# Routing in 28 pieces between tiles, and pick counts in other PSUM banks

### Which function is being tuned?

```python
scores = sigmoid(x @ router_w)                      # (T, 32)
scores_grouped = (scores + router_bias).reshape(T, 8, 4)
group_scores = top_k(scores_grouped, 2)[0].sum(-1)
masked = where(group not in top 4 of group_scores, 0, scores_grouped)
top_k_index = top_k(masked, 8)[1]
tkw = take(scores, top_k_index); tkw = 2.5 * tkw / tkw.sum(-1)
sort_idx = argsort(top_k_index.reshape(-1))         # picks in the order of experts
xs = repeat(x, 8)[sort_idx]
down = ragged FFN of xs: (silu(xs @ w_gate) * (xs @ w_up)) @ w_down
out = x + sum of down * tkw over the 8 picks + shared FFN of x
```

### Which lines change?

The routing on VectorE is divided into 28 pieces instead of 20: the scores into four, the groups into three, the counts into two, and each numbering pass is a piece of its own. A memset of the table of group comparisons falls away, since the diagonal is written by the comparisons too (the threshold moves by one). The largest picks, unchanged, stand before tiles 9 to 16 instead of 6 to 13, the weights before tile 16. TensorE counts in banks 2, 3 and 4 only: three matmuls behind tile 16, with no wait for a tile's hidden layer, and the fourth one tile later, when VectorE has copied bank 4. TensorE no longer waits behind the count for all copies. GpSimd starts to scatter the slot table four pairs of tiles later, so that it ends with shared tile 61.

```diff
--- before.py
+++ after.py
@@ -45,8 +45,8 @@
 EXP_C = [1.0, 1 / 2, 1 / 6, 1 / 24, 1 / 120, 1 / 720, 1 / 5040]
 TAKEN = -3.0e38
 
-ROUTE_STEPS = 20
-COUNT_TILE = 14
+ROUTE_STEPS = 28
+COUNT_TILE = 16
 COUNT_PAIR = COUNT_TILE // 2
 assert NT % 2 == 0 and NT <= MT - 1 and IB * H == CH
 
@@ -478,6 +478,7 @@
 
             first = ROUTE_STEPS // 2 + 1
             half = TT // 2
+            assert first == half - 1
             add_rows(0, 1, 0)
             with pool.Fori(1, first) as it:
                 for n in range(2):
@@ -500,9 +501,6 @@
                     pool.indirect_dma_start(out=slots[:, :], out_offset=bass.IndirectOffsetOnAxis(ap=stage_rows[:, k:k + 1].bitcast(U32), axis=0),
                                             in_=stage_picks[:, 2 * k:2 * k + 2], in_offset=None).then_inc(s_slot_st, 16)
 
-            with pool.Fori(0, half - 1 - first) as i:
-                for n in range(2):
-                    shared_step(i + first, n, 0, lambda: place(i, n))
             for n in range(2):
                 place(half - 1 - first, n)
                 added(half - 1, n)
@@ -516,9 +514,6 @@
             with pool.Fori(half + 1 - first, half) as i:
                 for n in range(2):
                     shared_step(i + first, n, 1, lambda: place(i, n))
-            with pool.Fori(first + half, SHT // 2 - 1) as it:
-                for n in range(2):
-                    shared_step(it, n, 1)
 
             pool.wait_ge(s_slot_st, 16 * TOPK * TT)
             load_idx_g(0, SHT)
@@ -987,19 +982,24 @@
                 link(v.tensor_scalar(wide(1), wide(0), -LOG2E, MAGIC, ALU.mult, ALU.add))
                 link(v.tensor_scalar(wide(1), wide(1), MAGIC, None, ALU.subtract))
                 link(v.scalar_tensor_tensor(wide(2), wide(1), -LN2_HI, wide(0), ALU.mult, ALU.subtract))
+
+            def scores_2():
+
                 link(v.scalar_tensor_tensor(wide(2), wide(1), -LN2_LO, wide(2), ALU.mult, ALU.add))
                 link(v.tensor_scalar(wide(3), wide(2), EXP_C[-1], None, ALU.mult))
-
-            def scores_2():
-
-                for coef in EXP_C[-2::-1]:
+                for coef in EXP_C[-2:-5:-1]:
+                    link(v.scalar_tensor_tensor(wide(3), wide(3), coef, wide(2), ALU.add, ALU.mult))
+
+            def scores_3():
+
+                for coef in EXP_C[-5::-1]:
                     link(v.scalar_tensor_tensor(wide(3), wide(3), coef, wide(2), ALU.add, ALU.mult))
                 link(v.tensor_scalar(wide(4).bitcast(I32), wide(1), 127.0, 2.0 ** 23, ALU.add, ALU.mult))
-
-            def scores_3():
-
                 link(v.scalar_tensor_tensor(wide(3), wide(3), 1.0, wide(4), ALU.add, ALU.mult))
                 link(v.tensor_scalar(wide(3), wide(3), 1.0, None, ALU.add))
+
+            def scores_4():
+
                 link(v.reciprocal(wide(0), wide(3)))
 
             def groups_1():
@@ -1015,23 +1015,22 @@
                 link(v.tensor_tensor(q4(3, 2), q4(2, 1), q4(2, 3), ALU.max))
                 link(v.tensor_tensor(q4(3, 1), q4(3, 1), q4(3, 2), ALU.max))
                 link(v.tensor_tensor(q4(2, 3), q4(3, 0), q4(3, 1), ALU.add))
-                link(v.memset(scr[:, 3:5, :], 0.0))
+
+            pairs = scr[:, 3:5, :].rearrange("p a (i g o) -> p (a i) g o", g=G, o=G)
 
             def groups_2():
 
                 gs = q4(2, 3).rearrange("p (i g) -> p i g", g=G)
-                pairs = scr[:, 3:5, :].rearrange("p a (i g o) -> p (a i) g o", g=G, o=G)
                 for o in range(G):
                     if o > 0:
-                        last = v.tensor_tensor(pairs[:, :, 0:o, o], gs[:, :, o].unsqueeze(2).to_broadcast([P, TT, o]), gs[:, :, 0:o], ALU.is_gt)
-                    if o < G - 1:
-                        last = v.tensor_tensor(pairs[:, :, o + 1:G, o], gs[:, :, o].unsqueeze(2).to_broadcast([P, TT, G - 1 - o]), gs[:, :, o + 1:G], ALU.is_ge)
+                        v.tensor_tensor(pairs[:, :, 0:o, o], gs[:, :, o].unsqueeze(2).to_broadcast([P, TT, o]), gs[:, :, 0:o], ALU.is_gt)
+                    last = v.tensor_tensor(pairs[:, :, o:G, o], gs[:, :, o].unsqueeze(2).to_broadcast([P, TT, G - o]), gs[:, :, o:G], ALU.is_ge)
                 link(last)
+
+            def groups_3():
+
                 link(v.tensor_reduce(q4(2, 0), pairs, AX_X, ALU.add))
-                link(v.tensor_scalar(q4(2, 1), q4(2, 0), TOPG - 0.5, None, ALU.is_lt))
-
-            def groups_3():
-
+                link(v.tensor_scalar(q4(2, 1), q4(2, 0), TOPG + 0.5, None, ALU.is_lt))
                 keep = q4(2, 1).unsqueeze(2).to_broadcast([P, TT * G, EG])
                 link(v.tensor_tensor(wide(3).rearrange("p (q m) -> p q m", m=EG), four, keep, ALU.mult))
                 link(v.tensor_scalar(wide(3), wide(3), 0.0, None, ALU.add))
@@ -1063,20 +1062,23 @@
                 link(v.memset(wide(3), 1.0))
                 link(v.memset(tte(3)[:, :, 0:1], 0.0))
 
-            def counts():
+            def counts_1():
+
+                v.wait_ge(s_count, 3)
+                v.tensor_copy(wide(2)[:, 0:512], bank[4][:]).then_inc(s_counted, 1)
+
+            def counts_2():
 
                 v.wait_ge(s_count, 4)
-                for c in range(2):
-                    last = v.tensor_copy(wide(2)[:, 512 * c:512 * c + 512], bank[4 + c][:])
-                link(last)
+                v.tensor_copy(wide(2)[:, 512:1024], bank[4][:]).then_inc(s_counted, 1)
+                v.wait_ge(s_counted, 2)
                 for c in range(2):
                     last = v.tensor_tensor(wide(0)[:, 512 * c:512 * c + 512], bank[2 + c][:], wide(2)[:, 512 * c:512 * c + 512], ALU.subtract)
                 last.then_inc(s_counted, 1)
-                v.wait_ge(s_counted, 1)
+                v.wait_ge(s_counted, 3)
+                link(v.tensor_tensor_scan(wide(2), wide(3), wide(2), 0.0, ALU.mult, ALU.add))
 
             def places_1():
-
-                link(v.tensor_tensor_scan(wide(2), wide(3), wide(2), 0.0, ALU.mult, ALU.add))
 
                 link(v.tensor_scalar(ei[:], eti(2)[:, :, TT - 1], float(P - 1), None, ALU.add))
                 link(v.tensor_scalar(ei[:], ei[:], 7, None, ALU.logical_shift_right))
@@ -1092,10 +1094,10 @@
                 link(v.tensor_scalar(pairs_i[:, 1:2], pairs_i[:, 0:1], 1, None, ALU.subtract))
                 link(v.tensor_scalar(pairs_i[:, 2:3], pairs_i[:, 0:1], SHT // 2, None, ALU.subtract))
 
-            def places_2():
-
                 link(v.tensor_tensor(wide(0), wide(0), wide(2), ALU.add))
                 link(v.tensor_tensor(eti(0), eti(0), ef[:, 6, :].unsqueeze(2).to_broadcast([P, E, TT]), ALU.add))
+
+            def places_2():
 
                 link(v.tensor_tensor_scan(wide(2), wide(3), wide(4), 0.0, ALU.mult, ALU.add))
                 link(v.tensor_tensor(wide(2), wide(2), wide(4), ALU.mult))
@@ -1147,29 +1149,24 @@
             step_dve(TT + 10)
             groups = TT // 8
             tile(0, 0, behind_hid=lambda: split_lo(2, range(PARTS), 0))
-            scores_1()
-            scores_2()
-            tile(0, 1)
-            scores_3()
-            tile(0, 2)
-            groups_1()
-            tile(0, 3)
-            groups_2()
-            tile(0, 4)
-            groups_3()
+            for t, piece in enumerate((scores_1, scores_2, scores_3, scores_4, groups_1, groups_2, groups_3)):
+                piece()
+                tile(0, t + 1)
             for f in range(8):
-                tile(0, 5 + f)
                 largest(f * groups, groups)
-            tile(0, COUNT_TILE - 1)
+                tile(0, 8 + f)
             weights()
             tile(0, COUNT_TILE)
-            counts()
+            counts_1()
+            tile(0, COUNT_TILE + 1)
+            counts_2()
+            tile(0, COUNT_TILE + 2)
             places_1()
-            tile(0, COUNT_TILE + 1)
+            tile(0, COUNT_TILE + 3)
             places_2()
-            for k in range(0, TOPK, 2):
-                tile(0, COUNT_TILE + 2 + k // 2)
-                numbered((k, k + 1))
+            for k in range(TOPK):
+                tile(0, COUNT_TILE + 4 + k)
+                numbered((k,))
             tile(0, ROUTE_STEPS)
             tables()
             tile(0, ROUTE_STEPS + 1)
@@ -1277,11 +1274,12 @@
             def count_picks():
 
                 pe.wait_ge(s_sel, 1)
-                pe.wait_ge(s_hlo, COUNT_TILE + 1)
-                for n, m in ((2, tri), (4, ones)):
-                    for c in range(2):
-                        pe.matmul(bank[n + c][:], m[:], sel_e[:, 512 * c:512 * c + 512], start=True, stop=True).then_inc(s_count, 1)
+                for n, m, c in ((2, tri, 0), (3, tri, 1), (4, ones, 0)):
+                    pe.matmul(bank[n][:], m[:], sel_e[:, 512 * c:512 * c + 512], start=True, stop=True).then_inc(s_count, 1)
+
+            def count_picks_rest():
                 pe.wait_ge(s_counted, 1)
+                pe.matmul(bank[4][:], ones[:], sel_e[:, 512:1024], start=True, stop=True).then_inc(s_count, 1)
 
```

(1 more changed line is left out.)

### What does the profiler show before the change?

One profiled execution on the slowest core, in us unless ns is written; L12 is line 12 of the kernel. 1 busy time (PEld: TensorE's weight loads), 2 busy tenths in 40 slices (PEclk: granted clock), 3 DMA queues, 4 the chain that ended last, 5 costly groups with the idle time before them and its releaser, 6 DMA issues.

```text
span 6203.7 us, 98330 instructions
## 1 busy us (share of the span) xinstructions
PE 6014.7 (97%) x26931; PEld 4976.4 (80%) x26933; DVE 4071.0 (66%) x8906; ACT 2020.1 (33%) x3511; POOL 3055.3 (49%) x2744
## 2 busy tenths in 40 slices
PE   5998899999999999999999999999999999999999
PEld 3887677878878888888888888888888888878887
DVE  7885778655556656676666666666676666676564
ACT  6774211222223223232322222223233333243222
POOL 6772001655145555555555555555555555555554
PEclk9999999999999999999999999999999999999999
DMA  3444422433355545576555555555576757577443
GB/s 122 165 152 136 108 61 50 91 78 65 65 102 104 106 65 107 104 145 106 107 104 107 103 108 105 106 105 106 105 147 114 138 111 140 103 152 138 65 65 61
DMA packets 310790, 655.01 MB, mean 106 GB/s; under 512 B 88447, under 2 KB 121217, under 8 KB 310721
## 3 DMA queue, kind: packets, MB, share of 16 engines
q0 software_dynamic: 155296, 322.67, 31.5%
q1 hardware_dynamic: 155424, 331.54, 22.2%
HBM read 441.39 MB, written 210.34 MB: 105 GB/s over the span
## 4 chain that ended last, share of the span: by engine, by line
PE 87%; DVE 6%; DMA 3%; issue 2%; ACT 1%; POOL 1%; DVEq 0%; SPq 0%; POOLq 0%; ACTq 0%
PE bank L1197 28%; PE bank L1199 28%; PE bank L1198 28%; DVE bank L940 2%; PE bank L1192 1%; DMA scr<-tokens 1%; DMA idx_g<-slots 1%; PE bank L1246 1%; DVE xT_lo L930 0%; DVE w_lo L776 0%; DMA scr<-tokens,idx_q 0%; DVE scr L925 0%; POOL scr L433 0%; DVE scr L1108 0%; SPq L261 0%
## 5 line engine op out<-in xcount | busy, mean ns | idle before, releaser
L1199 PE MATMUL bank<-w_hi,xT_lo 128*128 128x512 f32 x5856 | 2290.4, 391 | 0.0
L1197 PE MATMUL bank<-w_hi,xT_hi 128*128 128x512 f32 x5600 | 2195.5, 392 | 51.5 <-DVE xT_lo L930 44.3
L1198 PE MATMUL bank<-w_lo,xT_hi 128*128 128x512 f32 x5600 | 2189.4, 391 | 0.0
L940 DVE STREAM_TRANSPOSE bank<-silu 32x128 f32<-32x128 f32 x5344 | 1725.6, 323 | 77.8
L433 POOL DMA_INDIRECT scr<-tokens,idx_q x1088 | 1138.8, 1047 | 482.3 <-issue 241.1
L1199 PEld LDWEIGHTS bank<-w_hi,xT_lo 128*128 128x128 f32 x5856 | 1106.5, 189 | 232.3
L1197 PEld LDWEIGHTS bank<-w_hi,xT_hi 128*128 128x128 f32 x5600 | 1058.0, 189 | 279.8 <-issue 60.0
L1198 PEld LDWEIGHTS bank<-w_lo,xT_hi 128*128 128x128 f32 x5600 | 1058.1, 189 | 218.9
L1197 PE MATMUL bank<-w_hi,hT 128*128 128x512 f32 x2928 | 1145.3, 391 | 9.0 <-issue 4.5
L1198 PE MATMUL bank<-w_lo,hT 128*128 128x512 f32 x2928 | 1141.5, 390 | 0.0
L962 DVE TENSOR_TENSOR silu<-bank,silu 128x512 f32<-128x512 f32 x334 | 230.1, 689 | 1382.5 <-PE bank L1199 1296.5
(11 more groups left out here) (194 smaller groups left out, 4178.1 us busy)
## 6 DMA issues: line engine op xcount, KB each, us to landing
w_raw<-in_L_ffn_w_gate_dram SPq DMA_DIRECT2D x128, 512.0 KB, 10.2
w_raw<-in_L_ffn_w_up_dram SPq DMA_DIRECT2D x128, 512.0 KB, 15.2
w_raw<-in_L_ffn_w_down_dram SPq DMA_DIRECT2D x128, 512.0 KB, 8.5
scr<-tokens SPq DMA_DIRECT2D x64, 512.0 KB
out_dram<-row_out POOLq DMA_DIRECT2D x64, 512.0 KB, 14.2
scr<-tokens,idx_q POOLq DMA_INDIRECT x1088, 2.8
scr<-in_x_dram SPq DMA_DIRECT2D x32, 512.0 KB, 6.0
out_dram<-row_out SPq DMA_DIRECT2D x32, 512.0 KB, 8.4
```

Source lines behind the costliest of these rows:

```text
L940: last = v.transpose(bank[5][q * QP:(q + 1) * QP, :].rearrange("p (k r j) -> p k r j", k=IB, r=QB)[:, :, r], silu[r * QP:(r + 1) * QP, q * ...
L1197: pe.matmul(dst, xs[0], ws[0], start=first, stop=False)
L1198: pe.matmul(dst, xs[0], ws[1], start=False, stop=False)
L1199: return pe.matmul(dst, xs[1], ws[0], start=False, stop=last)
```

### What were the times without the change?

| what | us |
|---|---|
| median of 3 runs (lowest, highest) | 6206.94 (6190.06, 6209.35) |
| the profiled execution, its span | 6205.24, 6203.7 |
| TensorE busy (share of the span) | 6014.7 (97%) |
| VectorE busy | 4071.0 (66%) |
| GpSimd busy | 3055.3 (49%) |
| TensorE idle before L1197 for VectorE's xT_lo (L930), whole run | 44.3 |
| TensorE idle before the count (L1283) for VectorE's hT (L974) | 7.3 |
| one numbering pass: L1108, L1109, L1110, L1111 | 2.08 + 1.22 + 1.23 + 1.22 = 5.75 |
| a tile step with no wait of TensorE: L925 at 864.73, the next at 881.27 | 16.54 |
| the reciprocal of the scores (L1003) | 6.55 |
| routing memset of the group comparisons (L1018) | 1.77 |

### What happened to the run time?

The kernel now needs 0.5% less time.

The changed kernel takes 6173.1 us, the median of 6 runs (6171.55 to 6177.19); the kernel before takes 6205.38 us in 6 runs beside them (6190.06 to 6209.35). The ratio is 0.995, with a 95% interval from 0.994 to 0.996: faster by 32 us. The profiled execution took 6171.55 us, its span is 6170.1 us (before: 6203.7).

A forecast was written before the change was run, and what follows sets the result against it. TensorE was taken to bound the routing stretch, never regaining lost slots; numbering 19, counting 14, scores and groups 6 and small losses 3 us sum to about 42 us, giving 6165 us, between 6147 and 6182.

The forecast's parts named there:

- Numbering passes one by one: Numbering tiles: one 5.75 us pass per piece makes VectorE's tile 16.1 us, just inside 16.5; 19 us back.
- Counting in banks that no tile uses: At the count: TensorE no longer waits for hidden transposes or copies; of 15 us lost, 14 us come back.
- The scores: Scores and groups, 680 to 700 us: 35 slots, 8 us, lost; finer pieces of at most 6.6 us give 6 us.
- The late slot table: GpSimd's scatter: last store moves from 1582.3 us to near 1670, just ahead of the table's first read; expected to fit.
- The forecast's way to a slower end: Late table holds up first picked tiles and 16.1 us tiles do not fit; twenty tiles lose 3 us each: 6230 us.
- The rate: TensorE in the numbering rows: 450 matmuls taken as full, against which one row's 396 left 54 missing.
- the numbering term: Numbering tiles: missing slots of 32 in one row and 54 in the next, counted as 19 us back.
- other small losses: Remaining small losses of TensorE in the routing stretch, counted as 3 us.
- the first term: The numbering term: one pass per piece fits a tile step, 19 us back.

### Why was the prediction right, and where its sum was off?

The forecast was 6165 us with a range from 6147 to 6182, faster by over 0.3%. Measured were 6173.1 against 6205.4 us, in the range, 32 us gained where the forecast's sum was 42.

**The main cause: TensorE lost matmul slots in the routing stretch, and the change removes those losses.** Between 700 and 1100 us TensorE started 1603 matmuls before and 1762 after, 159 more; at 443 in 100 us, the rate without waits, that is 36 us. TensorE has hardly any idle time afterwards in which to make up a loss (it is busy 390 of the 390 us from 1300 to 1690), so what it saves there stays saved. Two parts of the change do this, each shown by putting back that part alone; their 95 and 61 matmuls are together 156 of the 159. The finer group pieces and the memset that falls away were not put back by themselves; 3 matmuls are left for them.

- *Numbering passes one by one.* The forecast: one pass of 5.75 us with VectorE's own 10.3 us fits into a tile step of 16.5 us, two do not; worth 19 us. The step is now 16.3 us and VectorE waits 0.42 us for TensorE in it. With the passes in pairs again the kernel took 6194.3 us, some 21 us more, with 95 matmuls fewer in the stretch (21 us); 5 us lost at the switch of the shared weights and 4.5 us won at the first picked tiles nearly cancel. Right in mechanism and size.
- *Counting in banks that no tile uses.* The forecast: no stop of TensorE for the hidden layer's turn and for the copies; worth 14 us. With the old counting alone put back the kernel took 6189.2 us, some 16 us more; 61 matmuls (14 us) were missing, 7.9 us in the wait for VectorE's turned hidden layer, 4.1 us in that for its copies and subtractions, the rest in matmuls at the low clock. Right.

The clock is part of the price of a stop. In the kernel before, TensorE stood still for 7.3 us before the count, and no matmul ran from 904 to 908 us; the granted clock was 0.71 in that stretch and 0.50, the lower of its two levels (1.2 GHz of 2.4), from 908 to 916. In the changed kernel it is 1.00 over 700 to 1100. Behind that stop, from 916 to 919 us, the chain of waits shows matmuls of 512 columns 0.43 us apart, and from 920 us on, at the full clock, 0.23. The Trainium skill, "TensorE: Matmul & The Clock Gate", section "Wait — 56ns, not 53.3ns?", gives 426.7 and 215.7 ns for 512 columns at the two levels; the trace agrees within a hundredth or two of a us.

Three steps of the sum were off:

- *The scores: 6 us counted, 1 us at most there.* I read the slots lost at 680 us as the cost of coarse pieces. They are the wait for the rows of the third tile: their load was issued at 661.4 us before and 659.5 after and landed 21 us later in both, beside the weights' loads (DMA share 0.92 and 0.77 from 640 to 660 and from 660 to 680 us after the change), and VectorE turned them at 682.1 and 680.9 us. With the scores in two pieces again the kernel took 6176.1 us, 3 us more, and TensorE had only 5 matmuls (1 us) fewer up to 1100 us. VectorE, 18.7 us busy out of 20 just before, looked like the cause; made idle (7.6 us busy), it turned the rows no sooner than they came. The Trainium skill, "Trainium Kernel Development and Optimization", section "Key Constraints", says that DMAs issued from the queues of SyncE, ScalarE and GpSimd all run on the same 16 DMA engines and interleave; the long landing fits that (both loads here are issued from SyncE's queue), and no run here separates the row load from the weights.
- *The late slot table: "I expect that to fit". It did not.* The forecast moved the last store of the scatter from 1582.3 us to near 1670 (eight steps of 16.5 us later, less the gain); it was issued at 1683.5. I had compared the scatter's end with the read by average shifts, and left out that one block takes GpSimd about a whole tile step, because it waits for the stores of the last one before its staging tile is free: 27 of the 32 blocks waited so, 93 us in all, against 7 blocks and 19 us before the change. GpSimd ran late to the end, and the first read of the table went out 9 us after ScalarE's last copy of a result that should have released it, against 1.4 us before the change. The first picked tile's rows came 28.5 us after the tile before them (22.0 before), and TensorE's waits at the first picked tiles rose from 10.1 to 17.2 us. With a second staging tile for the scatter, so that a block need not wait for the stores of the last, the gap was 21.8 us and the waits 9.6. Side by side the medians of the two kernels were 6171.4 us with one tile and 6169.7 with two (means 3.1 us apart), so that some 1.5 to 4 us of this reach the end. The forecast's way to a slower end was this late table together with numbering tiles too long for a step; the first came in small, the second not.
- *The rate.* I took 450 matmuls in 100 us for the full rate; it is 443, which made the numbering term 1.6 us too large. Of the 3 us for other small losses the rows show 7 matmuls in 720 to 740, 1.6 us; another 11 were missing in 960 to 980, but in a numbering tile, so that they belong to the first term.

So the sum, as the runs have it: 36 us in the routing stretch, about 1 before it and at the switch to the second half of the shared weights, 4 lost at the first picked tiles: 33, against 32 measured. The 10 us by which the forecast's 42 was too high are the scores (5), the late table (4) and the rate (1.6). The forecast time is off by 8 us and not by 10 only because the kernel before came out 1.6 us faster than in the three runs from which the forecast started (6205.4 against 6206.9).

### What carries over to other kernels?

When work is slipped between the tiles of a loop that another engine bounds, cost each piece against the slack of one step (here 16.5 - 10.3 = 6.2 us), not against the mean busy share; VectorE at 66% still stopped TensorE. When such work is spread over more steps, follow its consumer to its deadline, and ask what else paces it: here GpSimd needed a staging tile free for each block, and a second one took that wait away. A stall with a busy engine in front of it may still belong to a load that lands at the same moment; see which of the two ended last before pricing it.

### What did the runs show that was not expected?

- The first read of the slot table, 2 KB, came back 14 to 15 us after its issue (1685.84 to 1700.07 after the change, 1717.69 to 1733.06 before), while the median of these reads is 4.6 us. It is the one that is issued right behind an accumulating 512 KB store, whose own median to landing is 14.2 us. The next read, issued ahead of its store, was back in 4.9 us (1706.15 to 1711.02). That the one waits for the other was not tried; if so, a read ahead of the add could save part of the 9.6 us that TensorE still waits at the first picked tiles with two staging tiles.
- The attention stage, which no edit touches, varies between executions: VectorE's second turn of rows, behind it, came at 637.2 to 643.0 us in the eight traces. Differences of 2 us between kernels are not to be had from one trace's span.
- The switch to the second half of the shared weights lost between 34 and 65 matmuls of 886 in the eight traces (821 to 852 started in 1100 to 1300 us), up to 7 us between kernels whose tiles there are the same. In every trace TensorE's long waits there, 4.7 to 11.0 us in all, are for the split rows, and before its turns VectorE had waited for the load of a row tile: 10.1 us at 1249.90 us in the kernel before, 11.6 us at 1240.83 with the numbering passes in pairs, 6.3, 3.6 and 4.2 us in the changed kernel. So a row load is late here too, as at 680 us. What makes it late by different amounts is open.
